# Every second activation load issued from ScalarE's queue, and the weight precasts begun at a later head

**Profile.** How to read it: one execution, slowest core, us unless ns; L and a number is a source line. 1 busy time by engine, 2 the same in 40 slices (tenths; PEclk the granted TensorE clock), 3 DMA queues, 4 the chain that set the end, 5 groups by cost and what they waited for, 6 DMA issues and landing times.

```text
span 4832.7 us, 44961 instructions; the slowest of 8 cores (4784.2 to 4832.7 us)
## 1 busy us (share of the span) xinstructions
PE 2514.0 (52%) x15169; PEld 1296.6 (27%) x15169; DVE 1826.9 (38%) x3041; ACT 1356.9 (28%) x1576; POOL 11.1 (0%) x33
## 2 busy tenths in 40 slices
PE   2344425544656566666678778532101799943300
PEld 1222222322323233333343333221001344422100
DVE  3433331212334344444440000227885100042788
ACT  2433332323444444445440000051113100015111
POOL 0000000000000000000000000000000000000000
PEclk8677758877988898889879889756555899975655
DMA  4333346557532634541102232200000122210012
GB/s 160 130 118 119 122 122 96 89 95 105 75 75 61 105 44 96 105 93 48 36 6 82 88 92 82 88 1 0 0 0 0 53 67 67 67 44 1 0 52 87
DMA packets 230670, 334.63 MB, mean 69 GB/s; under 512 B 11122, under 2 KB 211826, under 8 KB 222066
## 3 DMA queue, kind: packets, MB, share of 16 engines
q1 hardware_dynamic: 227794, 260.48, 17.3%
q0 software_dynamic: 2656, 71.28, 10.7%
HBM read 386.23 MB, written 85.98 MB: 98 GB/s over the span
## 4 chain that ended last, share of the span: by engine, by line
PE 39%; DVE 22%; ACT 16%; issue 13%; DMA 4%; another core or an unknown queue 4%; DVEq 1%; ACTq 0%; SPq 0%
PE ps_b L1307 9%; PE ps_wo L813 9%; DVE probs L648 7%; PE ps_q L485 6%; ACT probsT L656 5%; PE pv L683 4%; PE ps_s L611 3%; ACT ln_bf L290 3%; DVE bn L265 3%; PE ps_t L306 3%; ACT wq_bf L553 2%; DMA xs_buf<-xq 2%; DVE x_res L1181 1%; PE ps_k L330 1%
## 5 line engine op out<-in xcount | busy, mean ns | idle before, releaser
L648 DVE TENSOR_TENSOR probs<-ps_s,dmask_s 128x512 f32<-128x512 f32 (+2 forms) x802 | 621.6, 789 | 999.4 <-PE ps_s L611 838.0
L485 PE MATMUL ps_q<-lnT_own,wq_bf 128*128 128x512 bf16 x2048 | 596.3, 405 | 382.8 <-ACT wq_bf L553 254.9
L656 ACT ACTIVATE probsT<-probs 128x1024 bf16<-128x1024 f32 (+2 forms) x678 | 541.3, 801 | 719.7 <-DVE probs L648 514.0
L813 PE MATMUL ps_wo<-wo_bf,attn_outT 128*128 128x512 bf16 x2048 | 461.1, 388 | 107.7 <-DVE x_res L827 98.6
L683 PE MATMUL pv<-vtiles,probsT 128*128 128x129 bf16 x3783 | 363.2, 234 | 290.5 <-ACT probsT L656 267.2
L1307 PE MATMUL ps_b<-wb_bf,ln2T 128*128 128x512 bf16 x2048 | 471.4, 388 | 17.0 <-DVE x_res L1320 9.8
L683 PEld LDWEIGHTS pv<-vtiles,probsT 128*128 128x128 bf16 x3783 | 265.9, 104 | 520.1 <-issue 496.3
L611 PE MATMUL ps_s<-q_bf,kfm 128*128 128x512 bf16 (+3 forms) x1432 | 353.9, 335 | 53.4 <-DVE probs L648 23.2
L306 PE MATMUL ps_t<-ident,ln_bf 128*128 128x128 bf16 x1280 | 139.4, 306 | 418.0 <-ACT ln_bf L290 418.0
L485 PEld LDWEIGHTS ps_q<-lnT_own,wq_bf 128*128 128x128 bf16 x2048 | 184.1, 102 | 522.1 <-issue 438.9
L813 PEld LDWEIGHTS ps_wo<-wo_bf,attn_outT 128*128 128x128 bf16 x2048 | 202.4, 100 | 366.0 <-issue 139.9
(11 more groups left out here) (209 smaller groups left out, 2067.3 us busy)
## 6 DMA issues: line engine op xcount, KB each, us to landing
xt<-xk SPq DMA_DIRECT2D x32, 2048.0 KB, 8.7
wqf<-wqkv SPq DMA_DIRECT2D x32, 2048.0 KB, 9.7
wo_bf_d<-wo POOLq DMA_DIRECT2D x4, 8192.0 KB, 74.8
wbt_bf_d<-wbt POOLq DMA_DIRECT2D x4, 8192.0 KB, 57.9
wo_bf<-wo_bf_d SPq DMA_DIRECT2D x128, 256.0 KB, 2.8
wb_bf<-wbt_bf_d SPq DMA_DIRECT2D x128, 256.0 KB, 2.8
xt<-xq SPq DMA_DIRECT2D x8, 2048.0 KB, 8.7
xs_buf<-xq SPq DMA_DIRECT2D x64, 256.0 KB, 3.1
```

The costliest lines, as they stand in the source:

```text
L485: PE.op(nc.tensor.matmul(ps_q[:], wq_bf[:, f, :], lnT_own[:, f, 512 * half:512 * (half + 1)], start=(f == 0), stop=(f == NF - 1)))
L648: VE.op(nc.vector.tensor_tensor(pview, sview, dmask_view(kx0, nk_), ALU.add))
L656: SC.op(nc.scalar.activation(probsT[:, pt3, 0:cols], probs[:, pp, 0:cols], AF.Exp, scale=slope))
L813: PE.op(nc.tensor.matmul(ps_wo[:, t, :], attn_outT[:, f, 128 * t:128 * (t + 1)], wo_bf[:, sl, ff, :], start=st, stop=spf))
```

**Old kernel.**

| what | value |
|---|---|
| time, median of 3 runs | 4867.66 us (4854.27 to 4903.89) |
| profiled execution: its own time, span of the slowest core | 4834.26 us, 4832.7 us |
| spans of the 8 cores | 4784.2 to 4832.7 us |
| busy share PE, DVE, ACT | 52%, 38%, 28% |
| first stage, mean DMA share (120 to 600 us) | 0.32 to 0.34 |
| DVE L265 `bn<-xt`: idle before it, released by DMA `xt<-xk` | 33.7 us in all |
| ACT L553 `wq_bf<-wqf`: idle before it, released by DMA `wqf<-wqkv` | 185.6 us in 7 waits |
| issues of the `wo` precasts (GpSimd) | 779.6, 935.3, 1098.6, 1270.9 us |

**Reference program.**

```python
def _layernorm(x, axis=-1, eps=1e-5):
    m = jnp.mean(x, axis=axis, keepdims=True)
    v = jnp.var(x, axis=axis, keepdims=True)
    return (x - m) / jnp.sqrt(v + eps)
...
# x: (2, 4096, 4096), 32 query heads of 128, one key and value head
qkv = hidden_states @ Wqkv
...
scores = jnp.einsum('bqhd,bkd->bhqk', q, k) * scale
...
scores = jnp.where(causal[None, None], scores + alibi[None], NEG_INF)
probs = jax.nn.softmax(scores, axis=-1)
attn = jnp.einsum('bhqk,bkd->bqhd', probs, v).reshape(B, S, H)
return attn @ Wo
...
x = x + _L0_attn_a_ref(_layernorm(x, axis=-1), L0_attn_a_Wqkv, L0_attn_a_Wo)
x = x + _L0_ffn_ref(_layernorm(x, axis=-1), ...)
x = x + _L0_attn_b_ref(_layernorm(x, axis=-1), ...)
x = x + _L0_ffn_ref(_layernorm(x, axis=-1), ...)
```

**Modification.** Tiles with an odd number are now loaded by a DMA issued from ScalarE's instruction stream, in program order ahead of that tile's layer norm, with semaphores of its own; tiles with an even number stay on the sync engine. The nine precasts, in the same order, are issued at heads 7, 9, 11 and so on to 23.

```diff
+    dXS = Dma(nc, nc.scalar, "xs2", top, nslots=3)
...
         dXK.qh.wait_ge(SC.sem, tok_wkvrp)
+        dXS.qh.wait_ge(SC.sem, tok_wkvrp)
...
             for idx, (kind, t) in enumerate(plan):
                 par = idx % 3
+                use_s = (idx % 2 == 1)
+                dmaq = dXS if use_s else (dXK if kind == "kv" else dXQ)
                 for (ue, ut) in state["xt_user"][par]:
-                    SP.wait(ue, ut)
-                if kind == "kv":
-                    tk = dXK.start(par, xt[:, par, :], xk[128 * t:128 * (t + 1), :])
-                else:
-                    tk = dXQ.start(par, xt[:, par, :], xq[128 * t:128 * (t + 1), :])
-                t_mb, t_ag = ln_stage1(xt[:, par, :], par,
-                                       dXK if kind == "kv" else dXQ, tk)
+                    (SC if use_s else SP).wait(ue, ut)
+                src_ap = (xk if kind == "kv" else xq)[128 * t:128 * (t + 1), :]
+                tk = dmaq.start(par, xt[:, par, :], src_ap)
+                t_mb, t_ag = ln_stage1(xt[:, par, :], par, dmaq, tk)
...
             for h in range(NH):
...
-                if h >= 1 and (h - 1) % 3 == 0:
+                if h >= 7 and (h - 7) % 2 == 0:
                     issue_precast()
```

**After the run.** Slower: a run takes 3.3% more time than it did.

The changed kernel took 5055.02 us (median of 10 runs, 5003.37 to 5116.14), the kernel before 4869.32 us (median of 10). In some executions the cores of one die, or of both, show a lower granted clock and the time is longer, so every ratio is taken over the other executions alone; here it is 1.0331, 95% interval 1.0272 to 1.0391, so 3.3% slower. The profiled execution took 5016.2 us, with a span of 5014.7 us on its slowest core (4937.4 to 5014.7 us over the cores).

A forecast was written before the change was run, and what follows sets the result against it. The prediction took the first stage to be bound by a serial round between VectorE and ScalarE, not by DMA. It summed 4867.7 + 205 (odd loads) - 36 (precasts) = 5037 us and predicted 5035 us, range 4990 to 5080 us.

The forecast's parts named there:

- The mechanism: First stage: ScalarE runs in order, so an odd load starts only after its whole previous round and is exposed.
- Odd tiles behind a key and value product: First stage, 8 odd tiles: landing (8.7 us) and statistics with gaps (5.4 us) both exposed, 14.1 us each, 113 us.
- Odd tiles in ordinary rounds: First stage, 11 odd tiles: a load issued at 227.64 lands at 236.3, adding 8.4 us each, 92 us.
- Tile 1: First stage, the first odd tile: its load moved to ScalarE was said to cost nothing.
- 205: First stage, all odd loads together: 92 us in ordinary rounds plus 113 us behind products, +205 us.
- The precasts: Attention: `wo` precasts at heads 7, 9, 11, 13 cost 37, 34, 31, 29 us, 131 instead of 166.8: -36 us.
- later precasts, of `wbt`: Attention, precasts after those of `wo`: they meet heads long enough either way, so no term in the sum.
- The rival: First stage: odd loads start early enough to stay hidden, only the precasts' -36 us remains, 4832 us; within 1%: chance 0.03.

**Why the prediction was right.**

The kernel became 3.3% slower because half of the activation loads started too late to be hidden. The prediction had said 5035 us (4990 to 5080), and 5055 us was measured. As a difference it had said 169 us; the ratio makes 161 us, and the spans of the profiled executions 182 us. With only the odd tiles' loads moved into ScalarE's stream the kernel took 5076 us, ratio 1.0425; with these loads still issued by ScalarE but directly behind the operation that frees the buffer, the ratio was 1.0001; and with them issued by the sync engine, but no earlier than ScalarE would have, it was 1.0379. The three together show the cause: the place in program order, and not the queue or the issuing engine.

**The mechanism: right.** The prediction held that ScalarE, which runs in order, can start an odd load only behind the whole round before. In the changed kernel the load went out 0.1 us after ScalarE's last eviction copy of the round began (268.34 and 268.46 us in one round), and VectorE's idle time ahead of the statistics rose from 33.7 to 365.7 us.

**Odd tiles behind a key and value product: right.** They were put at 14.1 us each, a landing of 8.7 us and statistics that no longer run under the product. On the slowest core the landings there were 8.1 to 9.4 us, 8.4 us on the mean.

**Odd tiles in ordinary rounds: too small.** They were put at 8.4 us each, with the landing time of a load by itself (8.7 us). This step missed. The sync engine sends the next even load as soon as its buffer is free, 3 us before ScalarE gets to the odd one, and the two are then in flight together: ten such loads of the slowest core landed in 11.7 to 13.4 us, mean 12.3. The last tile, which has no even load beside it, landed in 8.7 us. The 11 landings make 132.0 us in place of 95.7, 36.3 us more. With the even load held back until the odd one had landed, the ordinary landing was 8.6 us too, and on that core the first stage ended 35 us earlier (919.4 instead of 954.5 us).

**Tile 1: not free.** The prediction gave it no cost. Its load stands in ScalarE's order behind the operations that make tile 0's scale, which wait for tile 0's statistics; so it went out at 44.7 us, and the statistics of tile 2 began at 67.5 us instead of 60.2 us, 7.4 us later.

The corrected sum is 205 + 36.3 + 7.4 - 2.4 (the shorter landings behind the products) = 246 us; 241.6 us were measured for the first stage of the slowest core (231 us on the mean of the cores).

**The precasts: right for the move by itself.** The prediction held that a `wo` precast (a copy of a weight slice to bfloat16 in memory, issued by GpSimd) keeps the next weight load out for about 80 us, so that it costs less where heads are longer, and expected -36 us. On the slowest cores of the kernel before, the changed kernel and the one with the precasts moved alone, the waits for weights behind a `wo` precast ended 75 to 88 us after its issue. With the precasts moved alone, ScalarE's waits for weights fell by 28.8 us on the slowest core and by 35 us on the mean of the cores; the ratio was 0.9886 (about -56 us, interval -23 to -88). In the changed kernel the waits at the heads after 7, 9 and 11 came out nearly as said (39.4, 34.5, 30.2 us for 37, 34, 31), but the fourth was 16.8 us, not 29: head 13 already lasted 58 us (its precast was issued at 1623.9 us, its wait began at 1682.0), for which the prediction had some 50.

**What the moved loads do to the attention: left out.** In the changed kernel the attention of the slowest core was 59.6 us shorter, not 36, and ScalarE's waits for weights fell by 68 us on the mean of the cores (186.9 to 118.5 us). The precasts moved alone gave 35 us of that. With the odd loads alone moved, and every precast where it had been, the mean wait fell by 33 us. The prediction had no term for this. It shows on the later precasts, of `wbt`, which the prediction said would meet heads long enough either way: on the slowest core they cost 20.1 us before, 24.2 us with the precasts alone moved, and 5.6 us in the changed kernel. Why the moved loads shorten these waits is argued at the end and not shown.

The misses had opposite signs, some 37 us too little loss in the first stage and 24 us too little gain in the attention of the slowest core, and so the sum stayed within 20 us of what was measured. That they cancelled so far is luck; that the kernel is slower, and by well over 100 us, is not.

The rival, that the odd loads stay hidden and 4832 us come out, failed because each odd load stands in ScalarE's order behind the arithmetic of the round before: VectorE waited for a load 21 times, where it had waited twice.

The Trainium skill, page "DMA: Bandwidth & Descriptors", section "Issuing engines are not separate DMA queues", says that transfers started by the scalar, sync or gpsimd engine run on the same DMA engines and interleave, so that a second issuing engine saves only the time of starting them. The traces agree: a start took 0.33 us on either engine, a lone load landed in 8 to 9 us from either, and a load with another in flight landed in about 12 us on the slowest core of the changed kernel.

**What to carry to other kernels.**

A prefetch belongs on an engine that waits for nothing but the free buffer, or, in the stream of an engine that also computes, directly behind the operation that frees the buffer. Where a load is moved later, count what it now covers no more (the landing, and the work that used to run under something else), and look at which other transfer starts just before it: the landing time of a lone transfer is too short there. A background copy that keeps a small load out for about the same time wherever it is started (75 to 88 us on the slowest cores here) costs that time less the work that hides it, so it goes where the steps are long.

**What the runs showed of the hardware that had not been expected.**

Two 2 MB loads of one core, 3 us apart, took some 15 us from the first start (265.40) to the landing of the second (about 280.3), nearly twice the 8.1 us of one, though the mean DMA share of that stage is only 0.26. How much two such loads slow each other differs from core to core: in the kernel with the odd loads alone on ScalarE the second landed in 11.0 to 13.1 us on core 6 and in 10.2 to 11.3 us on core 4.

How fast a precast lands differs between the cores of one execution. DMA issues of the kernel with the odd loads alone on ScalarE, first core 4, then core 6 (8192 KB each, median us to landing):

```profile
wo_bf_d<-wo POOLq DMA_DIRECT2D x4, 8192.0 KB, 56.6
```

```profile
wo_bf_d<-wo POOLq DMA_DIRECT2D x4, 8192.0 KB, 73.8
```

Core 4 was the first and core 6 the last to reach the attention (the first weight cast at 940.7 and 977.1 us), and they waited 115 and 208 us for weights. Over the five kernels with the precasts where they had been, the mean wait falls as the cores come to the attention further apart: 189 us at 7 us (even loads held), 187 us at 10 us (before), 183 us at 16 us (odd loads early), 168 us at 21 us (odd loads late from the sync engine) and 154 us at 36 us (odd loads alone from ScalarE). This would explain why the odd loads alone cost less than their first stage on the mean of the cores, and why the kernel with held even loads gave its gain back. That it is the other cores' transfers that lengthen a precast is argued from these five profiles and was not isolated by a run.
